# One stage of a five-layer tower: reordered work, zeros stored in an earlier stage, gate sums made on VectorE

## The diff under test

Four things are done. The zeros of `slot_rows` and `result_rows` are stored by GpSimd at the start of the attention stage, from a tile of its own, and no longer in the fused stage. The sums of the gates are gathered by VectorE, which scales and adds the six tiles of a batch into one (48 instructions), and then TensorE sums each batch over its tokens with one matmul in place of six. The iteration of the fused stage is reordered on every engine: the pipeline has a fourth place (`done`), in which the last two key sums of a batch are taken; squares and norm sums are made in three parts as the matmuls end; TensorE turns the normalised tokens `xn` before the queries and without waiting for the sigmoid; the rates are copied out of PSUM and put through the sigmoid in the next iteration; the next batch's `xg` is made early. The products have four slots in place of three, and some small tiles share memory. What is left out below are declarations and further lines of the same moves.

```diff
+        zeros = m.sbuf("zeros", [128, max(per_part)])
+        zeros_made, zeros_stored = m.sem("zeros_made"), m.sem("zeros_stored")
...
+            @block.gpsimd
+            def _(pool):
+                nc.gpsimd.memset(zeros[:], 0.0).then_inc(zeros_made, 1)
+                pool.wait_ge(zeros_made, 1)
+                for flat, n in zip(flats, per_part):
+                    for k in range(ZERO_PARTS):
+                        pool.dma_start(flat[k], zeros[:, 0:n]).then_inc(zeros_stored, 16)
+                pool.wait_ge(zeros_stored, 2 * 16 * ZERO_PARTS)
...
-            for i in range(-1, B + 1):
-                body(i + 1 if i + 1 < B else None, i if 0 <= i < B else None, i - 1 if i >= 1 else None)
+            def batch(b):
+                return b if 0 <= b < B else None
+            for i in range(-1, B + 2):
+                body(batch(i + 1), batch(i), batch(i - 1), batch(i - 2))
...
-                nc.gpsimd.memset(out[0][:], 0.0).then_inc(out_made, 1)
-                pool.wait_ge(out_made, 1)
-                for flat, n in zip(flats, per_part):
-                    for k in range(ZERO_PARTS):
-                        pool.dma_start(flat[k], zeros[:, 0:n]).then_inc(zeros_stored, 16)
-                nc.gpsimd.memset(out[1][:], 0.0).then_inc(out_made, 1)
+                for u in range(2):
+                    nc.gpsimd.memset(out[u][:], 0.0).then_inc(out_made, 1)
...
-                for b in range(B):
-                    for t in range(NT):
-                        col = b * NT + t
-                        mm = nc.tensor.matmul(psum[7][:, b:b + 1], h[0:TT, col, :], rstd[0:TT, col:col + 1],
-                                              start=(t == 0), stop=(t == NT - 1))
                 pe.wait_ge(s["shifted"], 1)
-                nc.tensor.matmul(psum[6][:, 0:NTILES], ones[0:TT, :], shift[0:TT, :], start=True, stop=True
-                                 ).then_inc(s["sums_psum"], 1)
+                nc.tensor.matmul(psum[6][:, 0:NTILES], ones[0:TT, :], shift[0:TT, :], start=True, stop=True)
+                for g in range(2):
+                    pe.wait_ge(s["scaled"], g + 1)
+                    for b in range(4 * g, 4 * g + 4):
+                        mm = nc.tensor.matmul(psum[7][:, b:b + 1], heaps[0:TT, b, :], ones[0:TT, 0:1], start=True, stop=True)
+                mm.then_inc(s["sums_psum"], 1)
...
+                            if t == 4:
+                                pe.wait_ge(s["b_copied"], 2 * p)
                             mm = nc.tensor.matmul(psum[t // 2][0:TT, (t % 2) * 2 * D:(t % 2 + 1) * 2 * D],
                                                   xnT[:, t * TT:(t + 1) * TT], w_kq[:], start=True, stop=True)
-                        mm.then_inc(s["kq_psum"], 1)
-                    if k is not None:
-                        key_dots(k, 0, 3)
+                            if t % 2 == 1:
+                                mm.then_inc(s["kq_psum"], 1)
+                    if done is not None:
+                        key_dots(done, 10, 12)
...
-                        key_dots(k, 5, 7)
+                        key_dots(k, 3, 5)
                     if p is not None:
+                        pe.wait_ge(s["kqn_ready"], p + 1)
+                        rates(p, 0)
                         if e is not None:
                             pe.wait_ge(s["y_taken"], e + 1)
                         else:
                             pe.wait_ge(s["q_taken"], 2 * p)
+                        turned(3, kqn[:, :, 0:D], "k_psum")
+                    if k is not None:
+                        key_dots(k, 5, 7)
+                    if p is not None:
+                        pe.wait_ge(s["k_taken"], 2 * (p + 1))
...
+                        rates(p, 1)
                     if k is not None:
                         key_dots(k, 7, 10)
-                    if p is not None:
...
                     if e is not None:
                         pe.wait_ge(s["xn_ready"], NT * (e + 1))
-                        if p is not None:
-                            pe.wait_ge(s["b_taken"], 2 * (p + 1))
                         turned(0, xn, "xnT_psum")
+                    if p is not None:
+                        pe.wait_ge(s["v_taken"], 2 * (p + 1))
+                        turned(3, kqn[:, :, D:2 * D], "q_psum")
+                def rates(b, half):
+                    lo, hi = HALVES[half]
+                    pe.wait_ge(s["b_copied"], 2 * b + half)
+                    nc.tensor.matmul(psum[2][:, 0:hi - lo], w_b[:], xnT[:, lo:hi], start=True, stop=True
+                                     ).then_inc(s["b_psum"], 1)
...
+                def copy_rates(b, half):
+                    lo, hi = HALVES[half]
...
+                    act.wait_ge(s["b_psum"], 2 * b + half + 1)
+                    nc.scalar.activation(beta[:, b % 2, lo:hi], psum[2][:, 0:hi - lo], ACT.Identity).then_inc(s["b_copied"], 1)
+                def body(e, p, k, done):
+                    if k is not None:
+                        act.wait_ge(s["b_copied"], 2 * (k + 1))
+                        nc.scalar.activation(beta[:, k % 2, :], beta[:, k % 2, :], ACT.Sigmoid).then_inc(s["b_taken"], 1)
                     if p is not None:
...
                         for j in range(3):
-                            ins = nc.scalar.activation(kqn[0:TT, 2 * j:2 * j + 2, :], psum[j][0:TT, :], ACT.Square)
-                        ins.then_inc(s["sq_ready"], 1)
-                    if k is not None:
-                        cross(k, 0, 3)
+                            act.wait_ge(s["kq_psum"], 3 * p + j + 1)
+                            nc.scalar.activation(kqn[0:TT, 2 * j:2 * j + 2, :], psum[j][0:TT, :], ACT.Square
+                                                 ).then_inc(s["sq_ready"], 1)
+                        act.wait_ge(s["norm_sq"], 3 * (p + 1))
+                        nc.scalar.activation(norm[0:TT, :], norm[0:TT, :], ACT.Sqrt).then_inc(s["norm_ready"], 1)
+                    if done is not None:
+                        cross(done, 10, 12)
...
-                    if p is not None:
-                        act.wait_ge(s["norm_sq"], p + 1)
-                        nc.scalar.activation(norm[0:TT, :], norm[0:TT, :], ACT.Sqrt).then_inc(s["norm_ready"], 1)
+                    if k is not None:
+                        cross(k, 0, 3)
+                    if e is not None and e + 1 < B:
+                        normalized(e + 1, xg, "xg_ready")
                     if k is not None:
                         cross(k, 3, 5)
+                    if p is not None:
+                        copy_rates(p, 0)
+                        act.wait_ge(s["k_psum"], p + 1)
+                        copied(k_all[:, p, :], 3, "k_taken")
                     if e is not None:
                         act.wait_ge(s["var_ready"], e + 1)
                         nc.scalar.activation(tmp[0:TT, own(e)], var[0:TT, own(e)], ACT.Sqrt).then_inc(s["root_ready"], 1)
                     if k is not None:
                         cross(k, 5, 7)
+                    if e is not None:
+                        act.wait_ge(s["shift_ready"], e + 1)
+                        if e > 0:
+                            act.wait_ge(s["xnT_psum"], e)
+                        normalized(e, xn, "xn_ready")
                     if p is not None:
...
+                        copy_rates(p, 1)
                     if k is not None:
-                        cross(k, 7, 10)
+                        cross(k, 7, 8)
+                    if e is not None:
+                        act.wait_ge(s["xnT_psum"], e + 1)
+                        copied(xnT, 0, "xnT_ready")
                     if p is not None:
...
-                        normalized(e, xn, "xn_ready")
-                    if p is not None:
-                        if p >= 2:
-                            act.wait_ge(s["out_ready"], p - 1)
-                        for half, (lo, hi) in enumerate(HALVES):
-                            act.wait_ge(s["b_psum"], 2 * p + half + 1)
-                            nc.scalar.activation(beta[:, p % 2, lo:hi], psum[half][:, 0:hi - lo], ACT.Sigmoid
...
                     if k is not None:
-                        cross(k, 10, 12)
-                    if e is not None:
-                        act.wait_ge(s["xnT_psum"], e + 1)
-                        copied(xnT, 0, "xnT_ready")
+                        cross(k, 8, 10)
+                normalized(0, xg, "xg_ready")
...
+                heap_chain = Chain(dve, s["heap_chain"])
+                for g in range(2):
+                    for t in range(NT):
+                        for b in range(4 * g, 4 * g + 4):
+                            col = b * NT + t
+                            if t == 0:
+                                heap_chain.add(nc.vector.tensor_scalar(heaps[0:TT, b, :], h[0:TT, col, :], rstd[0:TT, col:col + 1],
+                                                                       None, ALU.mult))
+                            else:
```

(103 more changed lines are left out.)

32 lines of the change are left out of this document (6 added, 26 removed).

## The computation

```python
# _L0_ffn_ref: one expert for each batch, picked from the mean of the normalised tokens
scores = jax.nn.softmax(jnp.mean(x, axis=1) @ Wg + bg, axis=-1)
idx = jnp.argmax(scores, axis=-1)
gate = jnp.take_along_axis(scores, idx[:, None], axis=-1)
y = jnp.einsum('bsd,bdo->bso', x, We[idx]) + be[idx][:, None, :]
return gate[:, :, None] * y
# _delta_net: projections that the same stage makes for the delta rule
q, k, v = heads(Wq), heads(Wk), heads(Wv)
beta = jax.nn.sigmoid(heads(Wb))
q = q / jnp.linalg.norm(q, axis=-1, keepdims=True)
k = k / jnp.linalg.norm(k, axis=-1, keepdims=True)
def step(S, inp):                      # later solved in chunks of 10 tokens
    kt, vt, bt = ...
    pred = jnp.einsum('bhk,bhkv->bhv', kt, S)
    S = S + jnp.einsum('bhk,bhv->bhkv', kt, bt * (vt - pred))
```

## The kernel as it stood

| what | us |
|---|---|
| median of 3 runs | 1784.03 |
| lowest and highest | 1777.97 and 1786.07 |
| the profiled execution: its time, and its span | 1782.3, 1780.4 |
| busy in the span: PE, DVE, ACT, POOL | 1296.2, 969.6, 1016.2, 456.9 |
| attention stage, by its first issue of a load and its last matmul's end | about 209 to 601 |
| fused stage, by its first issue of a load and its last VectorE work's end | about 609 to 902 |

### One profiled run, no edit

How to read it: one execution, slowest core, us unless ns; L and a number is a source line. 1 busy time by engine, 2 the same in 40 slices (tenths; PEclk the granted TensorE clock), 3 DMA queues, 4 the chain that set the end, 5 groups by cost and what they waited for, 6 DMA issues and landing times. The chain is left out here.

```text
span 1780.4 us, 51239 instructions
## 1 busy us (share of the span) xinstructions
PE 1296.2 (73%) x16378; PEld 881.0 (49%) x16378; DVE 969.6 (54%) x4240; ACT 1016.2 (57%) x2816; POOL 456.9 (26%) x536
## 2 busy tenths in 40 slices
PE   7655399999999747767735666667788722999990
PEld 4344234444444534445424555555555511999990
DVE  1378523333333315888857999995677750333333
ACT  1134299999999325666525777775323211777860
POOL 0013200000000313555510111111065571555550
PEclk9866589999999757888755555555655555999995
DMA  3011533233331271333342333330011116766737
GB/s 82 5 52 68 131 42 53 52 52 52 52 52 26 74 274 31 143 108 147 124 154 73 93 94 93 93 93 10 3 37 31 30 41 215 218 211 205 211 119 212
DMA packets 151675, 171.45 MB, mean 96 GB/s; under 512 B 44295, under 2 KB 128413, under 8 KB 149662
## 3 DMA queue, kind: packets, MB, share of 16 engines
q1 hardware_dynamic: 131846, 137.56, 28.9%
q0 software_dynamic: 13504, 26.54, 4.6%
q10 hardware_dynamic: 6232, 6.14, 1.3%
HBM read 105.26 MB, written 69.60 MB: 98 GB/s over the span
## 5 line engine op out<-in xcount | busy, mean ns | idle before, releaser
L653 ACT ACTIVATE att_e<-tower_banks,att_guard 125x750 f32<-125x750 f32 x384 | 336.8, 882 | 29.8 <-PE tower_banks L568 27.3
L568 PE MATMUL tower_banks<-att_piece_b,att_piece_a 96*125 96x375 bf16 x768 | 207.4, 353 | 19.9 <-issue 8.2
L1438 PE MATMUL tower_banks<-delta_u_rows,delta_k_rows 26*32 26x64 f32 x2400 | 131.2, 306 | 93.4 <-DVE delta_u_rows L1562 81.6
L568 PEld LDWEIGHTS tower_banks<-att_piece_b,att_piece_a 96*125 96x125 bf16 x768 | 75.3, 137 | 176.9 <-ACT att_e L653 167.4
L2150 POOL DMA_INDIRECT result_rows<-experts_y,experts_index x128 | 127.8, 999 | 133.1 <-DVE experts_y L2273 103.6
L582 PE MATMUL tower_banks<-att_e,att_values 125*32 125x375 f32 x1536 | 161.5, 492 | 0.0
L1488 ACT ACTIVATE delta_state<-tower_banks,delta_masks 128x32 f32<-128x32 f32 x596 | 138.3, 283 | 20.0 <-PE tower_banks L1438 4.7
L1682 POOL DMA_INDIRECT slot_rows<-finish_rows,finish_slot_in x96 | 114.6, 1193 | 135.8 <-ACT finish_rows L1899 105.0
L1428 PE MATMUL tower_banks<-delta_keys,delta_state 32*32 32x10 f32 x4800 | 126.1, 205 | 14.1 <-issue 11.4
L2228 ACT ACTIVATE experts_inner<-tower_banks,routing_b 128x240 f32<-128x240 f32 x256 | 105.1, 462 | 45.0 <-PE tower_banks L2183 45.0
L2183 PE MATMUL tower_banks<-experts_xT,experts_w_chunks 128*128 128x240 f32 x512 | 116.2, 371 | 15.5 <-issue 14.8
(11 more groups left out here) (280 smaller groups left out, 2735.7 us busy)
## 6 DMA issues: line engine op xcount, KB each, us to landing
routing_w<-moe_w SPq DMA_DIRECT2D x128, 256.0 KB
chunk_coefficients<-fused_out SPq DMA_DIRECT2D x8, 2812.5 KB, 8.3
delta_coef<-chunk_coefficients SPq DMA_DIRECT2D x25, 900.0 KB, 4.9
head_pieces<-heads_pieces SPq DMA_DIRECT2D x8, 1125.0 KB, 5.2
att_piece_a<-head_pieces SPq DMA_DIRECT2D x96, 93.8 KB
att_piece_b<-head_pieces SPq DMA_DIRECT2D x96, 93.8 KB
slot_rows<-fused_out POOLq DMA_DIRECT2D x6, 1290.0 KB, 12.6
experts_x<-slot_rows SPq DMA_DIRECT2D x64, 120.9 KB
```

The lines of the kernel that those rows point to most:

```text
L568: mm = nc.tensor.matmul(psum[2 * (q % 2) + half][0:TT, 0:HALF], piece_a[:, g, q, j * TT:(j + 1) * TT], piece_b[:, g, q, half * HALF:(half ...
L653: nc.scalar.activation(e[0:TT, s % EBUFS, q, :].rearrange("p (a t) -> p a t", a=2), psum_banks[0:TT, 2 * (q % 2):2 * (q % 2) + 2, 0:HALF], ...
L1438: mm = nc.tensor.matmul(state_bank(q)[32 * w:32 * w + 32, :], k_rows[rows, half, u, q, :], u_rows[rows, u, q, 0:64], start=False, stop=Fal ...
```

## Timing with the edit

New time over old: 1.0065, so slower.

The changed kernel takes 1793.28 us (median of 9 runs, 1789.14 to 1799.66) against 1782.46 us of the kernel before (9 runs). The ratio is 1.0065, with a 95% interval of 1.0050 to 1.0081: slower by about 11.6 us by the ratio, and by 10.8 us by the two medians.

What follows compares the result with a forecast made beforehand. The fused stage was taken as bound by its first batch's wait for the zero stores, then by almost always busy VectorE. 17 + 20 - 14 = 23 us saved gave 1761 us, range 1738 to 1778 us.

Steps and rivals of the forecast that it cites:

- VectorE as the limit at about 25 us an iteration, 20 us saved: Fused iterations: the reorder cuts 27.8 us to VectorE's about 25, saving 2.5 to 3 us for some seven iterations.
- 2.5 us of idle time: Head of a fused iteration: VectorE waits about 2.5 us for TensorE, whose projections stand behind the sigmoid and the turn.
- 17 us saved at the start of the fused stage: First bias add moves from 652.25 to about 635 us, with earlier gates and expert weights no longer queued behind zeros.
- The gates, which were to come 5 us earlier: Start of the fused stage: VectorE's gate sums replace 20.6 us of matmul passes, bringing the gates some 5 us earlier.
- the 48 gate instructions, put at 10 us: VectorE's gate sums: 48 instructions at a statistics instruction's 0.21 us, about 10 us, plus the fill of the inverses behind.
- 14 us given back in attention: Attention's start: zeros share DMA engines with the first pieces; first scores up to 38 us later, taken as 14.
- The way named in which it could end slower: Zeros delay both first groups of pieces 38 us, new order meets a wait, iterations gain nothing: 21 us lost, 1805 us.
- the 38 us it allowed: Attention's start: zeros keep the DMA engines busy about 38 us and hold back both first groups of pieces that long.

## Review

### Why the prediction was wrong

It forecast 23 us saved: 17 at the start of the fused stage and 20 in its iterations, less 14 given back in attention. Measured are 11.6 us lost, by the ratio of 1.0065. (Below, what an edit saves against the changed kernel is taken from the ratios to the kernel before, which was measured beside each, and is uncertain by some 4 us.) The main cause of the miss, and of a change that ends slower where it should win, is that the reordered iteration puts GpSimd's expert bias and key products over VectorE's longest block of work, the eleven instructions in a row that invert the 5x5 blocks of a batch; there the two engines hold each other up. Moving the bias add and two of the products behind that block, and nothing else, took the changed kernel from 1793.3 to 1776.1 us, from 0.65% slower than before to 0.39% faster (ratio 0.9961, interval 0.9942 to 0.9980), which is 18.5 us saved.

- **VectorE as the limit at about 25 us an iteration, 20 us saved: the step that failed.** It took 27.8 us, subtracted 2.5 us of idle time, and held VectorE's work to be a constant. It is not: the same eleven instructions take 8.1 us with GpSimd all but idle, 12.2 us beside some 10 us of GpSimd's work in the order of before, and 14.7 us beside 12.7 us of it in the new order. In the order of before, ScalarE made the next batch's normalised tokens (`xg`) late, which happened to keep GpSimd's bias add out of most of the block; the new order makes them early. The idle time went only in part: from 724 to 845 us VectorE waited 15.2 us for TensorE before and still 9.6 us after, now for key sums that stand behind ScalarE's square root of the norms. Six iterations took 176.4 us in place of 169.7, and the end of the stage 2.8 us more; with only the old order put back they took 169.9 us, and the kernel 1788.5 us. With GpSimd's work moved behind the block they took 160.2 us, so some 9.5 us of the forecast 20 were there to be had in these six.
- **ScalarE's wait was the smaller part.** With the root moved behind the key sums the wait in VectorE's first corrections was gone, the iterations took 27.8 to 28.7 us in place of 30.2 to 30.6, and the kernel took 1784.2 us, 7.8 us less than the changed kernel. The block of inverses still took 14.3 to 15.1 us, beside 12.0 to 13.8 us of GpSimd's work: in the iteration looked at, five of its products stood beside the block in place of four.
- **17 us saved at the start of the fused stage: right in its cause, too large.** The wait for the zero stores is gone, but the first residual add, where the expert's result is added to the tokens, came only 6.2 us earlier (38.6 in place of 44.8 us into the stage). The gates, which were to come 5 us earlier, came 5.5 us later (29.6 against 24.0 us into the stage): the 48 gate instructions, put at 10 us, took 21 us. GpSimd's two fills of 4.8 us held up the first four for 9.65 us; with the fills put behind them all 48 took 12.4 us, the residual add came at 31.2 us, and the kernel took 6.1 us less than the changed one. Most of the rest of the mis-sizing is 0.27 us for one of these instructions where 0.21 us had been taken from another kind, and a wait of one more instruction on the moved fills, 1.5 us.
- **14 us given back in attention: the direction was right, the size too large.** The first scores came 8.9 us later and the stage took 8.0 us more (9.4 to 10.0 us more in four other traces with the zeros at the same place). With the zeros stored only after the first pieces had landed, the kernel took 1787.7 us, 7.7 us less than the changed kernel.
- **The way named in which it could end slower**, with a chance of 0.05 for any slower end, was the zeros holding back the pieces together with a new wait in the new order. Both happened, the first at a quarter of the 38 us it allowed. It did not name GpSimd's work over the inverses, although the trace before had the block at 12.2 us in the middle of the stage and at 8.2 us for the last batch, which is the sign of it.

The sum of the stages is 6.2 us saved at the start, 7.7 us lost in the rest of the fused stage, and 8.0 us lost in attention: 9.5 us slower in the profiled executions, whose whole spans differ by 10.2 us.

The rows show what holding up means: beside GpSimd's products, VectorE's products over 150, 300 and 450 elements all took 1.3 to 1.4 us, about the length of one GpSimd product, and without it 0.47, 0.54 and 0.63 us. The Trainium skill says in "SBUF — State Buffer", section "Who interferes with whom", that a VectorE instruction with two SBUF inputs contends with a GpSimd instruction that reads SBUF, and that the ports they share are an exclusive lock. These rows agree.

### What to carry to other kernels

An engine's busy time is not a fixed cost that a reorder leaves alone: where VectorE is the limit, look in the trace for the same instructions at different lengths, and read beside each what GpSimd does. Before work is made available earlier to an engine off the critical path, ask over which stretch of the limiting engine it will now run; here one moved bias add and one semaphore wait that held GpSimd back were worth 18.5 us. Put large stores that nobody waits for behind the first loads of a stage, and not beside them: that was worth 7.7 us here, though they then cost a wait of 2.0 us for the loads of the next batch.

### What the runs showed of the hardware

A VectorE instruction can stand for the whole length of a GpSimd instruction of a quite different size. A comparison with a scalar over one partition and 128 elements took 1.67 us in place of 0.21 and ended within 0.1 us of GpSimd's fill; four multiplications by a scalar over 125x128, issued while GpSimd made two fills, were not done until the fills were, and took 9.65 us in place of 0.87. In one batch of the changed kernel, a sum of two tensors over only 125x6 took 1.28 us beside a GpSimd key product of 1.32 us, in place of its usual 0.16. Not every kind does: beside the same fills VectorE's own fill took its usual 3.18 us, and a difference of two tensors in SBUF, over one partition, its usual 0.28 us. The Trainium skill has this distinction in the same section of "SBUF — State Buffer": `tensor_scalar` can enter a mode that takes the shared pair of ports, and two SBUF inputs contend with GpSimd's reads, not with an instruction that only writes. These rows agree, though no trace shows the mode that an instruction took. GpSimd pays too: its bias add over 125x768 took 1.80 us alone and 2.3 to 2.4 us beside the block of inverses.
